# Attention with two heads on half arrays, and experts in 39 blocks of 128 slots with weight copies beside the first blocks

### What does this kernel compute?

```python
# x: (8, 2048, 1024) f32; _layernorm before each part, residual added after it
Q, K, V = (proj(Wq, bq), proj(Wk, bk), proj(Wv, bv))          # 16 heads of 64
scores = jnp.einsum('bhqd,bhkd->bhqk', Q, K) / math.sqrt(D_K)
scores = scores + _rel_bias_matrix(rel_bias, S)[None]         # distance clipped to +-128
attn = jax.nn.softmax(scores, axis=-1)
out = jnp.einsum('bhqk,bhkd->bhqd', attn, V)                  # then out @ Wo.T + bo
...
probs = jax.nn.softmax(x_flat @ gate_w.T, axis=-1)            # 8 experts
topk_probs, topk_idx = jax.lax.top_k(probs, 2)
hidden = jax.nn.relu(jnp.einsum('th,ehf->tef', x_flat, w1) + b1[None])   # 1024 -> 4096
all_out = jnp.einsum('tef,efh->teh', hidden, w2) + b2[None]              # 4096 -> 1024
# y = sum over the two chosen experts, weighted by topk_probs
```

### What was edited?

Attention: both heads of a pair are taken in one step of 1024 keys-by-queries columns each (32 steps for a pair, 256 in all). Head 0 sits on rows 0 to 63 and head 1 on rows 64 to 127 of the array, in K and in Q. The bias matmul is gone: outside the band around the diagonal the bias is a constant in the exponent, and inside it VectorE multiplies by the exponential of the table. The weighted values have V as the stationary side and 512 queries as columns; the softmax sums go by DMA to 32 partitions, are inverted, go to DRAM and are spread over 64 partitions. V is projected once for all heads during the first norm, and the Q and K of the next pair are projected between the steps of this one. Experts: 39 blocks of 128 slots, weights in 4 pieces for each matrix. The copies to bf16 come in 128 pieces, at most two under way: 72 are issued in attention, 8 by the output projection, 8 ahead of the weight loads in each of the first six blocks. The diff is cut to its core; left out are the new layouts, the first norm, the projections, the bound, and the routing with 39 for 23 blocks.

```diff
+NSTEP = 32
+NG = NPAIR * NSTEP
+LAG = 7
+RCP_LAG = 21
+MUL_LAG = 29
+NCAST = 128
+CAST_ATT = 72
+CAST_WO = 8
+CAST_BLK = 8
...
-BLK = 256
-NB = 23
+BLK = 128
+NB = 39
+NPC = 4
...
+        def den_row(q, h):
+            sl = q % 3
+            e.wait_ge(S.pv_ev, 2 * q + h + 1)
+            if q >= 2:
+                e.wait_ge(S.pv_rcp, q - 1)
+            if q:
+                e.wait_ge(den_in[h], 16 * q)
+            e.dma_start(DEN[h * 16:(h + 1) * 16, (q % 2) * 32:(q % 2 + 1) * 32],
+                        U[64:65, sl * 1024 + h * 512:sl * 1024 + (h + 1) * 512]
+                        .rearrange("o (a b) -> o a b", b=32)).then_inc(den_in[h], 16)
+
+        def reciprocal_rows(q):
+            par = q % 2
+            e.wait_ge(S.pv_rcp, q + 1)
+            if q >= 2:
+                e.wait_ge(rb_in[0], 16 * (q - 1))
+                e.wait_ge(rb_in[1], 16 * (q - 1))
+            e.dma_start(rd_d[par].rearrange("(a b) -> a b", b=32),
+                        RCP[:, par * 32:(par + 1) * 32]).then_inc(S.rd_out, 16)
+            e.wait_ge(S.rd_out, 16 * (q + 1))
+            if q >= 2:
+                e.wait_ge(S.ctx_ev, 2 * (q - 1))
+            for h in range(2):
+                e.dma_start(RB[par][:, h * 512:(h + 1) * 512],
+                            rd_d[par:par + 1, h * 512:(h + 1) * 512].broadcast_to([64, 512])).then_inc(rb_in[h], 16)
...
-            e.dma_start(w1b_d[c * 1024:(c + 1) * 1024].rearrange("(p i) c -> p (i c)", i=8),
-                        w1_d[c * 128:(c + 1) * 128], max_dma_last_dim=8192).then_inc(w1c[c], 16)
-            e.dma_start(w2b_d[c * 1024:(c + 1) * 1024].rearrange("(p i) c -> p (i c)", i=8),
-                        w2_d[c * 128:(c + 1) * 128], max_dma_last_dim=8192).then_inc(w2c[c], 16)
...
+        def cast_piece(n):
+            c, m, k = n // 16, n % 2, (n // 2) % 8
+            if n >= 2:
+                pc, pk = (n - 2) // 16, ((n - 2) // 2) % 8
+                e.wait_ge((w1c, w2c)[m][pc], 16 * (pk + 1))
+            src, dst, done = ((w1_d, w1b_d, w1c), (w2_d, w2b_d, w2c))[m]
+            e.dma_start(dst[c * 512 + k * 64:c * 512 + (k + 1) * 64],
+                        src[c * 512 + k * 64:c * 512 + (k + 1) * 64],
+                        max_dma_last_dim=8192).then_inc(done[c], 16)
+
+        for n in range(CAST_ATT):
+            cast_piece(n)
...
+        for n in range(CAST_ATT, CAST_ATT + CAST_WO):
+            cast_piece(n)
...
+        def scores(g):
+            c, s = g // NSTEP, g % NSTEP
+            qc, j = s // 8, s % 8
+            if g == 0:
+                e.wait_ge(S.v_ev, NTS)
+                e.wait_ge(S.ln_copy, NTS)
+            if s == 0:
+                e.wait_ge(S.qk_ev, 8 * (c + 1))
+            if g >= 2:
+                e.wait_ge(S.s_exp, 2 * g - 1)
+            elif g == 1:
+                e.wait_ge(S.s_exp, 1)
+            for half in range(2):
+                kc = 2 * j + (half if kind(qc, j) not in ("first", "last") else 1 - half)
+                for h in range(2):
+                    hb = h * 64
+                    m = e.matmul(SR[(2 * g + h) % 3][:, half * 512:(half + 1) * 512],
+                                 KP[c % 2][hb:hb + 64, kc * 128:(kc + 1) * 128],
+                                 QP[c % 2][hb:hb + 64, qc * 512:(qc + 1) * 512], start=True, stop=True)
+                    if half:
+                        m.then_inc(S.s_mm, 1)
+
+        def weighted_values(p):
+            q, h, i = p // 8, (p // 4) % 2, p % 4
+            c, qc = q // 4, q % 4
+            if i == 0 and 2 * q + h:
+                e.wait_ge(S.pv_ev, 2 * q + h)
+            for j in (2 * i, 2 * i + 1):
+                g = 8 * q + j
+                if (g, h) in BAND:
+                    e.wait_ge(S.e_mul, BAND[(g, h)])
                 else:
-                    e.wait_ge(S.bnd_red, 16 * c + i - 3)
-                e.matmul(S_ps[:, j * 512:(j + 1) * 512], onesb[h * 64:h * 64 + 64, :],
-                         QSQ[h * 64:h * 64 + 64, j * 512:(j + 1) * 512],
-                         start=True, stop=True).then_inc(S.bnd_mm, 1)
-
-            e.wait_ge(S.bnd_fin, 6 * (c + 1))
-            e.wait_ge(S.k_ev, 8 * (c + 1))
-            e.wait_ge(S.v_cp, 2 * (c + 1))
-            e.wait_ge(S.pool_ones, 35)
-            for h in range(2):
-                e.wait_ge(rt_in[h], 16 * (c + 1))
-                for qc in range(4):
-                    n0 = c * 64 + h * 32 + qc * 8
-                    for kcp in range(8):
-                        reg = kcp % 2
-                        if n0 + kcp >= 2:
-                            e.wait_ge(S.s_exp, n0 + kcp - 1)
-                        for sub in range(2):
-                            kc = 2 * kcp + sub
-                            off = h * 4096 + 2047 - 128 * kc + qc * 512
-                            e.matmul(sreg[reg][:, sub * 512:(sub + 1) * 512], identb[:],
-                                     RT[:, off:off + 512], start=True, stop=False)
-                            m = e.matmul(sreg[reg][:, sub * 512:(sub + 1) * 512],
-                                         KP2[:, h * 2048 + kc * 128:h * 2048 + (kc + 1) * 128],
-                                         QP[:, qc * 512:(qc + 1) * 512], start=False, stop=True)
-                        m.then_inc(S.s_mm, 1)
-                    for qt in range(4):
-                        i = (c * 2 + h) * 16 + qc * 4 + qt
-                        cp = qt % 2
-                        if i >= 2:
-                            e.wait_ge(S.pv_ev, i - 1)
-                        for kc in range(16):
-                            if qt == 0 and kc % 2 == 0:
-                                e.wait_ge(S.s_exp, n0 + kc // 2 + 1)
-                            m = e.matmul(cslot[cp][:],
-                                         PBT[:, kc * 512 + qt * 128:kc * 512 + qt * 128 + 128],
-                                         VTM[:, kc * 130 + h * 65:kc * 130 + h * 65 + 65],
-                                         start=(kc == 0), stop=(kc == 15))
-                        m.then_inc(S.pv_mm, 1)
-                        e.wait_ge(S.pv_ev, i + 1)
-                        if i:
-                            e.wait_ge(S.ctx_cp, i)
-                        e.transpose(PT_ps[0:64, cp * 128:(cp + 1) * 128],
-                                    ctxh[:, cp * 64:(cp + 1) * 64], identb[:]).then_inc(S.ctx_tr, 1)
-
-
-        e.wait_ge(S.ctx_cp, 256)
+                    e.wait_ge(S.s_exp, 2 * g + h + 1)
+                for kc in (2 * j, 2 * j + 1):
+                    vo = (kc * H + 2 * c + h) * 65
+                    po = pslot(g, h) + half_of(qc, j, kc) * 512
+                    m = e.matmul(PV[0:65, :], VT[:, vo:vo + 65], PH[h][:, po:po + 512], start=(kc == 0), stop=(kc == 15))
+            m.then_inc(S.pv_mm, 1)
...
+        for g in range(NG + LAG):
+            c, s = g // NSTEP, g % NSTEP
+            if g < NG:
+                scores(g)
+                if c + 1 < NPAIR:
+                    for i, s0 in enumerate(CH_START):
+                        if s0 <= s < s0 + 3:
+                            lo, hi = CH_SPLIT[i][s - s0], CH_SPLIT[i][s - s0 + 1]
+                            if lo < hi:
+                                project(c + 1, i, lo, hi)
+            if g >= LAG:
+                weighted_values(g - LAG)
...
         for b in range(NB):
+            while cast < NCAST and cast < CAST_ATT + CAST_WO + CAST_BLK * (b + 1):
+                cast_piece(cast)
+                cast += 1
+            if b + 1 < E:
+                e.wait_ge(w1c[b + 1], 128)
+                e.wait_ge(w2c[b + 1], 128)
...
+            for i in range(NPC):
                 if nxt:
-                    e.wait_ge(S.p1_mm, 32 * b + 4 * (i + 1))
+                    e.wait_ge(S.p1_mm, 32 * b + 8 * (i + 1))
...
                 for dc in range(NDC):
-                    o = (fc // 4) * 4096 + dc * 512 + (fc % 4) * 128
-                    m = e.matmul(p1_ps[n % 2][:, 0:BLK], W1[:, o:o + 128],
+                    o = (fc // 8) * 8192 + dc * 1024 + (fc % 8) * 128
+                    m = e.matmul(p1_ps[n % 4][:, 0:BLK], W1[:, o:o + 128],
                                  XT[:, xo + dc * BLK:xo + (dc + 1) * BLK],
                                  start=(dc == 0), stop=(dc == NDC - 1))
                 m.then_inc(S.p1_mm, 1)
...
+            for fc in range(32):
+                if fc % 8 == 0:
+                    if b:
+                        e.wait_ge(w2p[fc // 8], 16 * b)
+                    elif fc == 0:
+                        e.wait_ge(S.w2s, 16 * NPC)
+                e.wait_ge(S.relu, 32 * b + fc + 1)
+                for half in range(2):
+                    o = fc * 1024 + half * 512
+                    m = e.matmul(p2_ps[half][:], HID[:, fc * BLK:(fc + 1) * BLK], W2[:, o:o + 512],
+                                 start=False, stop=(fc == 31))
+                if fc % 8 == 7:
                     m.then_inc(S.p2_piece, 1)
...
+        def scale_band(g, h):
```

(119 more changed lines are left out.)

969 lines of the change are left out of this document (534 added, 435 removed).

### What does the profiler show before the change?

The page is one execution under the profiler, slowest core; times in us unless marked ns, Lnnn a source line. Parts: engine busy times, 40 slices in busy tenths (PEclk is TensorE's granted clock), DMA queues, the critical chain, the costliest instruction groups (busy, mean ns, idle before and its releaser), DMA issues.

```text
span 3682.3 us, 48299 instructions; the slowest of 8 cores (3491.5 to 3682.3 us)
## 1 busy us (share of the span) xinstructions
PE 2681.7 (73%) x17749; PEld 1474.9 (40%) x17749; DVE 736.6 (20%) x1683; ACT 951.6 (26%) x1331; POOL 624.3 (17%) x655
## 2 busy tenths in 40 slices
PE   0477576766766667566636368998988989989899
PEld 0233232332323233232312245555555555555565
DVE  3612314141141413214113300010000000100000
ACT  0043341414324232342311112212222122122121
POOL 4200000000000000000000143333333333333331
PEclk9877777777777777677767679999999999999999
DMA  9941978959598695969742402506422361524100
GB/s 177 109 50 25 108 83 92 109 65 110 66 109 95 78 109 65 108 70 108 88 122 78 145 24 62 183 26 220 159 90 97 136 227 36 196 94 164 33 1 1
DMA packets 141765, 360.82 MB, mean 98 GB/s; under 512 B 72509, under 2 KB 72765, under 8 KB 123112
## 3 DMA queue, kind: packets, MB, share of 16 engines
q0 software_dynamic: 131264, 319.03, 51.6%
q1 hardware_dynamic: 10280, 38.71, 3.2%
HBM read 750.17 MB, written 171.05 MB: 250 GB/s over the span
## 4 chain that ended last, share of the span: by engine, by line
PE 66%; DVE 10%; ACT 10%; issue 8%; DMA 2%; another core or an unknown queue 1%; POOL 1%; DVEq 1%; SPq 1%; ACTq 0%; POOLq 0%
PE p_ps L605 19%; PE p_ps L624 18%; ACT PBT L951 8%; PE S_ps L511 6%; PE S_ps L513 5%; PE CTXPS L525 5%; PE S_ps L464 3%; PE wo_ps L546 2%; DVE ctxh L754 2%; PE S_ps L452 2%; DVE BND L734 2%; PE PT_ps L533 2%; PE S_ps L492 1%; DVE recipc L750 1%
## 5 line engine op out<-in xcount | busy, mean ns | idle before, releaser
L605 PE MATMUL p_ps<-XT,W 128*128 128x256 bf16 x5888 | 708.0, 282 | 125.7 <-ACT HID L975 80.9
L951 ACT ACTIVATE PBT<-S_ps,BND 128x1024 bf16<-128x1024 f32 x512 | 552.2, 1111 | 673.4 <-PE S_ps L513 670.6
L605 PEld LDWEIGHTS p_ps<-XT,W 128*128 128x128 bf16 x5888 | 553.8, 101 | 281.0 <-issue 154.4
L975 ACT ACTIVATE HID<-p_ps,b1x 128x256 bf16<-128x256 f32 x736 | 345.5, 473 | 1219.8 <-PE p_ps L605 1128.4
L624 PE MATMUL p_ps<-W,HID 128*128 128x512 bf16 x2944 | 658.6, 379 | 0.0
L511 PE MATMUL S_ps<-RT,identb 128*128 128x512 bf16 x1024 | 468.2, 457 | 196.7 <-DVE BND L742 126.6
L513 PE MATMUL S_ps<-QP,KP 128*128 128x512 bf16 x1024 | 462.3, 451 | 0.0
L624 PEld LDWEIGHTS p_ps<-W,HID 128*128 128x128 bf16 x2944 | 284.2, 98 | 344.2 <-issue 20.8
L511 PEld LDWEIGHTS S_ps<-RT,identb 128*128 128x128 bf16 x1024 | 111.2, 109 | 497.0 <-issue 449.7
L525 PE MATMUL CTXPS<-VTM,PBT 128*128 128x65 bf16 x4096 | 245.4, 225 | 56.8 <-ACT PBT L951 56.7
L911 DVE COPY XT<-t_ps 128x1024 bf16<-128x1024 bf16 x46 | 31.8, 692 | 1200.7 <-PE t_ps L585 1200.7
(11 more groups left out here) (142 smaller groups left out, 1371.4 us busy)
## 6 DMA issues: line engine op xcount, KB each, us to landing
w1b<-w POOLq DMA_DIRECT2D x8, 8192.0 KB, 87.7
w2b<-w POOLq DMA_DIRECT2D x8, 8192.0 KB, 163.5
RT<-rexp POOLq DMA_DIRECT2D x16, 1024.0 KB, 21.4
X<-x SPq DMA_DIRECT2D x4, 2048.0 KB, 22.7
W<-w1b SPq DMA_DIRECT2D x8, 1024.0 KB, 21.8
out<-X SPq DMA_DIRECT2D x16, 512.0 KB, 2.9
W<-w2b SPq DMA_DIRECT2D x8, 1024.0 KB
xn<-lntm SPq DMA_DIRECT2D x16, 256.0 KB, 2.1
```

Of the source, the lines that this page charges most:

```text
L605: m = e.matmul(p1_ps[n % 2][:, 0:BLK], W1[:, o:o + 128], XT[:, xo + dc * BLK:xo + (dc + 1) * BLK], start=(dc == 0), stop=(dc == NDC - 1))
L951: e.activation(PBT[:, kcp * 1024:(kcp + 1) * 1024], sreg[kcp % 2][:], AF.Exp, bias=BND[:, h:h + 1], scale=1.0).then_inc(S.s_exp, 1)
L975: e.activation(HID[:, fc * BLK:(fc + 1) * BLK], p1_ps[n % 2][:, 0:BLK], AF.Relu, bias=b1x[:, (b % 2) * 32 + fc:(b % 2) * 32 + fc + 1], sca ...
```

### How fast was the old version?

| stretch (us) | what runs | PE busy | ACT busy | granted clock | DMA share | GB/s |
|---|---|---|---|---|---|---|
| 0 to 100 | layer norm | 10.11 | 4.22 | 1.00 | 1.02 | 171 |
| 600 to 1000 | attention | 260.91 | 144.17 | 0.73 | 0.80 | 90 |
| 1000 to 1500 | attention | 324.78 | 148.98 | 0.73 | 0.82 | 92 |
| 2000 to 2100 | output projection, second norm | 49.64 | 13.15 | 0.71 | 0.36 | 122 |
| 2500 to 3000 | expert blocks | 456.23 | 113.11 | 0.96 | 0.42 | 146 |
| 3000 to 3600 | expert blocks | 547.12 | 135.23 | 0.97 | 0.28 | 95 |

### What was expected?

Bounds in turn: TensorE and its handovers in attention, latency between attention and experts, TensorE in the experts. 870 (attention with prologue) + 230 + 550 + 1190 = 2840 us, said as 2820; range 2600 to 3040.

### What happened to the run time?

Run time went down by 16.8%.

The changed kernel takes 3083.18 us (median of ten runs, 3040.62 to 3129.64), against 3694.05 us (3659.47 to 3775.53) for the kernel before on the same chips: a ratio of 0.832 (95% interval 0.827 to 0.837), 611 us less. The forecast was 2820 us with a range of 2600 to 3040: the direction was right, the time lies above the range. In some executions of either kernel one die shows a lower clock and the time is some per cent longer; the medians take these in, and the ratios with an interval leave them out. The profiled execution has a span of 3043.3 us on core 5, the core shown of before as well.

A forecast was written before the change was run, and what follows sets the result against it.

The forecast's parts named there:

- The step of attention: Attention, two heads a step: 2.2 us of ScalarE, some ten 512-column matmuls; taken as 2.9 us, 256 steps 740 us.
- way to a slow kernel: Softmax sums: one DMA hop for each of 32 chunks behind a copy, adding 4280 us, about 7100 us; slower: 0.03.
- The prologue: Ahead of attention: taken as 130 us, so that attention ends near 870 us.
- The copies: First six expert blocks: 8 weight copies each ahead of their loads, 82 us, with the loads 92, together 550 us.
- The 10 us a block added for loads: First six expert blocks: loads bring each block from 82 us of copies to 92 us.
- The other blocks: The other 33 expert blocks: about 31 us each, plus six changes of expert, 1190 us.
- a change of expert: In the other 33 blocks: 16.8 MB, 54 us at 310 GB/s, not hidden in a block; six add 28 us each.
- Output projection and routing: Between attention and experts: 280 us before, 230 with the projection's weights loaded early; blocks start near 1100 us.
- The clock: TensorE in attention: ten matmuls of a step take 2.1 us at full clock, 2.9 at the 0.73 granted before.

### Why the forecast of a gain was right and its size wrong

**What made the kernel faster.** Attention. The kernel before took 1683 us from its first exponential to its last, the changed one 856 us, with the same 512 exponentials of 1.11 us. ScalarE's waits account for it: for scores 671 us before and 326 after, and at the changes of pair 492 us before and none after, because projections, norms and bound of the next pair now run between the steps of this one. 345 + 492 us is 837 us for the 827 won. Of TensorE's lighter work, the part that was taken apart is small: with the bias matmul and whole arrays put back, everything else as changed, the ratio to the kernel before was 0.851 for 0.832, some 70 us, and attention took 925 us for 856. Whole arrays alone cost nothing (3076 us for 3083, attention 857 us). The 70 us are what the bias matmul costs in the rebuilt kernel, at a granted clock of 0.91 to 1.00. In the kernel before, at 0.73, 1024 such starts at 282 ns held TensorE for 289 us, so there its removal may have been worth more. The rest would be the new order of the work and the remainder of the rebuilt step, the wide matmuls of the values, with neither their transposes nor the handover to VectorE for each 128 queries. That is read from the traces; neither was put back by itself, so how the 827 us divide between them is not shown.

**The step of attention, 2.9 us forecast, 3.35 measured: the term that was missed most, 138 us.** The sum had priced the engines: 2.2 us of ScalarE, some ten slots of TensorE at the old clock. The engines in fact did better than that, a median step of 2.37 us, and this error hid part of the other. What the sum left out is that the copies, counted only as something that had to fit beside attention, lengthen every small transfer in it. The bias table landed in 24.1 us beside the copies and in 4.3 us without them, the softmax sums in 8.7 and 1.7 us. VectorE works in order, so 13 waits for the table, 144.8 us, stopped the values and then the scores too. With no copies in attention, it took 707 us for 856, a mean step of 2.77 us; with only the table's work moved 18 steps later it took 764 us, and the kernel 2951 us. So of the copies' 149 us, 92 could be had back by asking for the table later; the waits for the softmax sums grew from 28 to 121 us in exchange. The forecast had named a small transfer behind a copy as its way to a slow kernel, but for the sums and at 158.6 us a hop, taken from a transfer that shared GpSimd's queue with the copies. Here the sums went by SyncE's queue, and the delay was 7 us, not 150. Two things differ from that transfer, though, the queue and the copies, which were of 8 MB there and of 1 MB here, at most two under way, each landing after some 19 us; no run tells them apart. The Trainium skill, "DMA: Bandwidth & Descriptors", section "Queues, rings and completion order", says that each DMA engine goes round between the queues it has work for, a packet at a time; the trace agrees as far as it goes, since the sums, on another queue than the copies, landed 7 us late and not a copy's 19 us.

**The prologue, 130 us forecast, 223 measured: 93 us.** The forecast gave no working for it. The work began 125 us late: VectorE's first instruction waited for a load of 32 KB, which stood behind sixteen loads of tokens and several others on its queue (in the kernel before VectorE had it after 38.5 us). It was not the copies: with none in attention the start moved by 12 us. With four small loads issued ahead of the tokens, the norm started at 26 us, and the first exponential came at 182 us instead of 223. Then TensorE's first transpose waited until 55 us for a small load of gate weights that it does not use, and later stood still for 37 us, because VectorE, in the middle of the norm, waited 33.5 us for the first pair's bias table. Some 40 of the 93 us are so shown to be the order of the loads; that these two waits hold most of the rest is read from the trace and was not tried.

**The copies, 550 us forecast for the first six blocks, 515 measured.** The copies' own price, 82 us a block from the time that two of them took before, was right: the second to the fourth took 81.4, 81.0 and 80.9 us. The 10 us a block added for loads did not show in these; the first was shorter (58.9), the fifth and sixth longer (92.6 and 119.5). Copies and the more numerous blocks together are why the experts take 140 us more than before. Where no copy runs, 33 blocks took 35.0 us each; 39 of those would be 1366 us, less than the 1530 of the kernel before.

**The other blocks, 1190 us forecast, 1155 measured.** Nearly right by luck, through two errors that offset: the median block took 34.0 us and not 31 (half of the 66.7 us of a block before, for half the columns, would have given 33), and a change of expert little (the longest of these blocks was 43.8 us, 10 more) instead of 28 us.

**Output projection and routing, 230 us forecast, 272 measured.** Loading the projection's weights early took 41 us of wait away, as expected, and no time was won: from 1095 to 1104 us twelve loads of tokens and 8 MB of W1 are issued ahead of the first outputs, eight copies follow from 1131 us on, and the chain of waits has 46, 24 and 25 us of a store of normalized tokens there. That the copies matter here one run does show: with none in attention and 16 of them beside the output projection instead of 8, the stretch from the last exponential to the first matmul of the experts took 452 us instead of 293, and ScalarE once waited 185.5 us for such a store. The share of the token and W1 loads was not tried by a run.

**The clock.** Taken as the 0.73 of before, it was 0.83 beside the copies and 0.95 without them. That makes the ten slots of the sum shorter than forecast. What the higher clock was worth in the gain was not tried; the kernel before, which waited 671 us for scores, had them at 0.73.

### What carries over to other kernels?

Bulk copies "beside" another stage are not free because bandwidth is left over: take every small transfer that an in-order engine waits for, and price it at its landing time beside the copies (here three to six times that of an idle queue), then move its consumer later, which here was a change of a few numbers and worth 109 us. Before crediting a saving on an engine, ask whether that engine sets the pace of a step; here running the scores in pairs on half arrays was worth nothing, and even on TensorE the two changes of shape around them took back half of what the pairs saved. And at a program's start, small constants go ahead of the bulk on their queue: four such loads put first brought the first exponential 41 us forward.

### What did the runs show of the hardware that was not expected?

Matmuls on different halves of the array's rows ran beside one another in whatever order they were issued: four of 512 columns took 0.60 us for 1.03, even with the two of one half issued in a row. There, in all 256 steps, the first matmul of the second half started 6 to 10 ns behind the first of the first half, ahead of one that was issued before it. Matmuls of 64 and of 128 rows in turn started 320 ns apart instead of 216, at full granted clock, 104 ns for each change of shape. That agrees with the Trainium skill, "TensorEngine Tiling (Array Packing)", section "Key Properties", by which different tiles work in parallel and a change of the tiling mode first drains TensorE.
